# Issuing the stores of the spilled attention steps from GpSimd's queue instead of SyncE's

### What does this kernel compute?

```python
f1 = einsum('hnd,hd->hn', Xw, V[:, 0]);  f2 = einsum('hnd,hd->hn', Xw, V[:, 1])
sig = sigmoid(f1[:, :, None] + f2[:, None, :])        # 4 heads x 4096 x 4096
att = softmax(where(adj != 0, adj * sig, -inf), -1)   # local and long range: the same adj
Xa  = einsum('hij,hjd->hid', att, Xw)                 # first application
emb = mlp_block(batchnorm(Xa))
Y   = elu(einsum('hij,hjd->hid', att, emb) @ W)       # second application, the same att
x   = layernorm(x + mlp_block(Y))
out = layernorm(x @ w0 + sum_k (adj^k x) @ wk)        # three hops
```

### What was edited?

The stores of the odd steps move from SyncE's program into GpSimd's, in a loop of their own ahead of GpSimd's first batch-norm power. Each waits for both halves of its step to be masked, as before. They move the same bytes to the same place. Since GpSimd issues them, the start value that GpSimd adds to the semaphores of `reused` is no longer given to `spilled`, and the three kinds of waits on it lose that offset.

```diff
-        reused = [contracted, adj8_out, spilled,
+        reused = [contracted, adj8_out,
                   hop_evac, cast_done, hop_contracted]
...
-            def spill(it, t):
-                sp.dma_start(scores_dram[ds(it, 1), t // 2].rearrange("a p x -> p (a x)"),
-                             ring[:, t].rearrange("p h i -> p (h i)")).then_inc(spilled[t], 16)
...
             def read_adjacency(b, j, last):
...
-                    if t % 2 == 0 and (t or not isinstance(j, int) or j):
-                        before = (it, t - 1) if t else (it - 1, STEPS - 1)
-                        sp.wait_ge(masked[before[1]], 2 * before[0] + 2)
-                        spill(*before)
...
-                if last:
-                    spill(it, STEPS - 1)
...
             def read_masks(b, j, last):
...
-                    if t % 2:
-                        spill(it, t)
...
                 if t % 2:
-                    act.wait_ge(spilled[t], 16 * it + START)
+                    act.wait_ge(spilled[t], 16 * it)
...
+            def spill(it, t):
+
+                pool.wait_ge(masked[t], 2 * it + 2)
+                pool.dma_start(scores_dram[ds(it, 1), t // 2].rearrange("a p x -> p (a x)"),
+                               ring[:, t].rearrange("p h i -> p (h i)")).then_inc(spilled[t], 16)
+
+            for b in range(BLOCKS):
+                with pool.Fori(0, ITERS) as j:
+                    for t in (1, 3):
+                        spill(b * ITERS + j, t)
             bn_pow(0)
```

More of the change, by code:

```diff
@@ L403, in _ @@
             for t in (1, 3):
-                sp.wait_ge(spilled[t], 16 * APP + START)
+                sp.wait_ge(spilled[t], 16 * APP)
                 sp.wait_ge(masked[t], 2 * APP)
@@ L804, in _ @@
             act.wait_ge(coefficients_ready, 1)
-            act.wait_ge(spilled[1], 16 * APP + START)
+            act.wait_ge(spilled[1], 16 * APP)
             mlp("enc", PARAMS.index("enc_mlp_b"))
```

### What does the profiler show before the change?

One profiled execution on the slowest core, in us unless ns is written; L12 is line 12 of the kernel. 1 busy time (PEld: TensorE's weight loads), 2 busy tenths in 40 slices (PEclk: granted clock), 3 DMA queues, 4 the chain that ended last, 5 costly groups with the idle time before them and its releaser, 6 DMA issues.

```text
span 2427.8 us, 28079 instructions
## 1 busy us (share of the span) xinstructions
PE 2135.5 (88%) x10012; PEld 1080.8 (45%) x10012; DVE 1314.0 (54%) x1260; ACT 1894.0 (78%) x1006; POOL 31.9 (1%) x41
## 2 busy tenths in 40 slices
PE   6998877777778777779898999979999999999997
PEld 2333222222222222243333333334788888888886
DVE  6888876688788666666666676653111111112211
ACT  7999999989999999659898999644555555555553
POOL 0000000000000000000000000001000000000000
PEclk8999999999999999899999999989999999999999
DMA  7999644589985445168888888423333333333332
GB/s 256 354 345 339 254 173 181 207 283 339 329 320 212 177 173 199 61 234 322 317 327 339 309 330 311 187 78 139 113 91 88 97 92 91 87 90 100 107 112 84
DMA packets 181874, 500.44 MB, mean 206 GB/s; under 512 B 10912, under 2 KB 121888, under 8 KB 154304
## 3 DMA queue, kind: packets, MB, share of 16 engines
q1 hardware_dynamic: 176480, 468.31, 54.2%
q0 software_dynamic: 3328, 16.78, 2.0%
q10 hardware_dynamic: 2016, 14.68, 1.7%
HBM read 327.69 MB, written 172.03 MB: 206 GB/s over the span
## 4 chain that ended last, share of the span: by engine, by line
PE 48%; ACT 22%; issue 12%; DVE 11%; DMA 7%; ACTq 0%; SPq 0%; DVEq 0%; POOL 0%; POOLq 0%
PE psA L663 14%; PE psB L663 14%; ACT ring L735 9%; ACT ring L712 8%; DVE ring L951 7%; PE psA L528 7%; PE psB L639 5%; ACT ring L744 4%; PE psB L534 3%; DMA mask<-adj_scratch 3%; DMA adj_scratch<-mask 2%; PE psB L528 2%; DMA scores_scratch<-ring 1%; DVE hT L994 1%; DVE cexp L991 1%
## 5 line engine op out<-in xcount | busy, mean ns | idle before, releaser
L951 DVE TENSOR_TENSOR ring<-ring,mask 128x2048 f32<-128x2048 f32 x384 | 862.6, 2288 | 359.2 <-ACT ring L712 193.1
L528 PE MATMUL psA<-ring,lhs 128*64 128x512 f32 x3072 | 711.3, 609 | 214.4 <-DVE ring L951 195.6
L735 ACT ACTIVATE ring<-f_rows,f_half 128x2048 f32<-128x2048 f32 x382 | 742.3, 1989 | 32.4 <-PE psA L528 13.7
L855 ACT ACTIVATE adjr<-adj 128x2048 fp32r<-128x2048 uint8 x192 | 368.0, 1917 | 325.5 <-PE psA L663 164.8
L528 PEld LDWEIGHTS psA<-ring,lhs 128*64 128x64 f32 x3072 | 236.9, 139 | 669.1 <-issue 591.1
L712 ACT ACTIVATE ring<-ring 128x4096 f32<-128x4096 f32 x128 | 461.2, 3604 | 0.0
L663 PE MATMUL psA<-q,adjr 128*128 128x512 f32 (+1 forms) x1536 | 350.6, 390 | 0.0
L663 PE MATMUL psB<-q,adjr 128*128 128x512 f32 (+1 forms) x1536 | 350.1, 389 | 0.0
L663 PEld LDWEIGHTS psA<-q,adjr 128*128 128x128 f32 x1536 | 288.5, 188 | 60.2 <-issue 0.5
L663 PEld LDWEIGHTS psB<-q,adjr 128*128 128x128 f32 x1536 | 288.4, 188 | 59.7
L534 PE MATMUL psB<-ring,ones 128*32 128x512 f32 x2048 | 246.2, 598 | 0.0
(11 more groups left out here) (102 smaller groups left out, 745.1 us busy)
## 6 DMA issues: line engine op xcount, KB each, us to landing
scores_scratch<-ring SPq DMA_DIRECT2D x64, 2048.0 KB, 7.6
ring<-scores_scratch SPq DMA_DIRECT2D x64, 2048.0 KB, 8.5
mask<-in_adjT SPq DMA_DIRECT2D x64, 1024.0 KB, 8.4
adj<-adj_scratch SPq DMA_DIRECT2D x192, 256.0 KB, 2.6
mask<-adj_scratch SPq DMA_DIRECT2D x128, 256.0 KB, 6.7
adj_scratch<-mask SPq DMA_DIRECT2D x64, 256.0 KB, 8.7
f_rows<-f_scratch ACTq DMA_DIRECT2D x14, 1024.0 KB, 8.2
xw_scratch<-products POOLq DMA_DIRECT2D x8, 1536.0 KB, 6.7
```

The lines of the kernel that those rows point to most:

```text
L528: mm = pe.matmul(acc[D * hh:D * hh + D, at], lhs[:, t, hh * D:(hh + 1) * D], ring[:, t, hh, at], start=first, stop=last, tile_position=(0, ...
L735: act.activation(ring[:, t, hh], f1, ACT.Tanh, bias=f2_half[:, ds(j * STEPS + t, 1), 2 * q + hh], scale=0.5).then_inc(tanh_done[t], 1)
L855: act.activation(adjr[:, s].rearrange("p t x -> p (t x)"), adj8[:, s], ACT.Copy).then_inc(cast_done[s], 1)
L951: dve.tensor_tensor(ring[:, t, hh], ring[:, t, hh], m, ALU.mult).then_inc(masked[t], 1)
```

### How fast was the old version?

| quantity | value |
|---|---|
| time, median of 3 | 2430.41 us |
| time of the profiled execution, and its span | 2430.4 us, 2427.8 us |
| busy over the span | PE 2135.5, ACT 1894.0, DVE 1314.0, POOL 31.9 us |
| 120 to 220 us (block 0) | ACT 100.00 of 100 us, PE 90.11, DVE 86.02; DMA share 0.98, 342 GB/s |
| 520 to 620 us (block 2) | ACT 93.31 of 100 us, PE 79.32, DVE 90.25; DMA share 0.91, 317 GB/s |
| 820 to 930 us (block 3) | ACT 110.00 of 110 us, PE 83.22, DVE 69.91; DMA share 0.45, 173 GB/s |
| stores `scores_scratch<-ring` | 64, 2048 KB each, 7.6 us to landing (median) |
| stores `adj_scratch<-mask` | 64, 256 KB each, 8.7 us to landing (median) |
| stores `xw_scratch<-products`, from GpSimd, 1618 to 1720 us | 8, 1536 KB each, 6.7 us to landing (median); the typical issue took 0.79 us on GpSimd |

### Faster or slower?

The kernel needs nearly the same time, 0.26% more.

The changed kernel takes 2436.24 us (median of 9 runs, 2429.13 to 2438.14) against 2429.83 us of the kernel before in the same set; the ratio is 1.0026, with a 95% interval of 1.0015 to 1.0038. Run a second time beside two of the experiments it took 2433.74 us against 2428.98, ratio 1.0015 (1.0005 to 1.0025). It is slightly slower, by about 5 to 6 us. The profiled execution took 2437.09 us, with a span of 2434.4 us.

The account below looks back on a forecast made before the run. ScalarE was taken to set the pace, with 13.0 us idle ahead of its tanh; up to 5 us saved and some microseconds of new waits summed to near zero net, so 2432 us, between 2421 and 2449.

Parts of the forecast that it names:

- the side: Whole kernel: no change forecast; faster by over 0.2% with chance 0.22, within 0.2% with 0.43, slower with 0.35.
- ScalarE bounds the stage; at most 13 us can be saved: Between 18 and 960 us ScalarE sets the pace, idle only 13.0 us ahead of tanh, 5.0 us ending with a store.
- The few microseconds that the second queue was to give back: Blocks 0 and 2: byte stores and adjacency loads run beside a spill, perhaps regaining a few of the 5.0 us.
- SyncE was not late, so nothing is won by unloading it: 64 issues, 23 us in all, leave SyncE, none on the path; the store shown left 0.03 us after its mask.
- The room: Store issued at 199.13 us: 11.6 us until tanh overwrites its slot, median landing 7.6 us, some 3.5 us free.
- the order in which the bytes go hardly changes: Stores moved to GpSimd's queue: byte order claimed nearly the same, number of bytes unchanged; no separate time given.
- near zero net: Sum for the whole change: up to 5 us saved against some microseconds of new waits.
- some microseconds of new waits: Loss term of the sum, set against up to 5 us saved; a spill may land later beside other transfers.
- The strongest way to the other side: Blocks 0 and 2: shared engines stretch 32 spills about 0.7 us past their room, ScalarE waits, about 2452 us; no separate chance.

### Why was the prediction right or wrong?

The forecast was no change, 2432 us with a range of 2421 to 2449. The kernel took 2436.24 us against 2429.83, 0.26% more (0.15 to 0.38%), and 0.15% more (0.05 to 0.25%) when run again. The time lies in the range; the side, a small loss, was not the forecast one.

**Main cause of the loss.** On SyncE's queue a store went behind what was issued ahead of it and ahead of what was issued behind it. From GpSimd's queue it runs beside both, and where there is little time to spare, the store or the transfer beside it comes too late. Lining up the profiles exp by exp shows where the first application lost most of its 3.8 us (8.9 us in a second profile of the same kernel, whose numbers stand in brackets):

- At the boundary of the first two blocks, 2.7 us (3.2 us). The last store of block 0, issued 0.14 us after the first of two 1 MB loads (0.13 us in the second profile), landed 13.7 us (14.2 us) after its issue instead of 11.1, and ScalarE waited 2.54 us (3.05 us) where it had not waited. While its 2.10 MB went out, SyncE's queue moved 1.26 MB. With these two loads moved some 20 us later, and all 64 stores still on GpSimd, the store landed in 10.9 us and the wait was gone. With only four stores on GpSimd, and this one issued 0.20 us ahead of the load, SyncE's queue moved 0.24 MB meanwhile, and the store landed in 11.2 us, without a wait.
- At the second store of all, 1.2 us (2.2 us). It landed in 9.9 us instead of 7.5, and the slot was needed 7.9 to 8.8 us after the issue. In every profile with this store on GpSimd's queue ScalarE waited for it, 1.1 us or more; in the three with it on SyncE's it did not, one of which started 2.4 us early, so the wait is not the price of an early start.
- Early in block 3, 0.9 us in both. A mask read of 256 KB, issued 0.56 us ahead of the last store of block 2, landed in 12.9 us (13.2 us) instead of 7.6; VectorE waited 2.10 us for it in the first profile, the next odd stores were issued late, and ScalarE waited 0.84 us (0.79 us). With that store on SyncE's queue nothing was lost there.

At the boundary of blocks 1 and 2 the last store of block 1 landed in 14.1 us instead of 12.4, but the distance fell by 0.8 us in one profile and grew by 1.6 us in the other. It also moved, by 0.3 and 1.4 us, in two kernels that had this store on SyncE's queue, so no cost is shown there.

The waits are shown, and so is what makes them. The times follow them only in part. With the four stores that waited or made others wait put back on SyncE's queue, the first application lost only 0.8 us in the profile, yet the kernel took 2431.61 us, +0.14% (0.05 to 0.24%), no less than the changed kernel's second +0.15%. With those four alone on GpSimd's queue it lost 3.2 us, started 2.4 us earlier, and took the time of before (1.0000, 0.9991 to 1.0009). With the two loads later the ratio was 1.0008 (0.9998 to 1.0018). From the last exp on, where all these kernels run the same code, the distance to the kernel before changed by -4.6 to +2.4 us up to the last output store. Scatter of that size hides effects of this size; how the 5 to 6 us of the medians divide among the three places is not settled.

**ScalarE bounds the stage; at most 13 us can be saved.** Right, and none was. Of the 13.0 us of idle time before, some 6.5 and not 5.0 were waits for stores, since two waits that the profile names "issue" (0.68 and 0.86 us) ended with a landing store too. The wait at the head of block 2, 7.4 us before, was 6.7 us in one profile of the changed kernel and 9.1 us in the other. The few microseconds that the second queue was to give back to loads and byte stores showed in their landings (byte stores 7.7 instead of 8.7 us), not in the time, since ScalarE did not wait for them.

**SyncE was not late, so nothing is won by unloading it.** Right. The Trainium skill says in "Trainium Kernel Development and Optimization", section Key Constraints, that the queues of SyncE, ScalarE and GpSimd run on the same 16 engines and interleave, and that issuing from several of them only saves issue time; the runs agree: 64 issues left SyncE, and no run with them on GpSimd was faster than before.

**The room: 11.6 us against a landing of 7.6, some 3.5 us free.** Right in its mechanism, and the reason why the loss is so small, but thinner than forecast. The median of 7.6 us is that of all blocks; in block 0 the median landing was 8.3 us, and the store that was shown took 9.1 us. It rose to 10.1 us there, and the room shrank to 11.1 us by the later issue. Some 1.0 us was left, not 3.5; that still fits. Shown by taking the rest away: with every store issued about 2.5 us later still, the kernel took 2469.98 us, 1.7% more, with the waits in the two blocks that also load the adjacency and none in the steady part of the other two.

**The step that failed: "the order in which the bytes go hardly changes", and with it the sum "near zero net".** The sum used one store from the steady part of block 0 and the median landing. The cost lies in the exceptions. The last store of block 0 had 11.1 us to landing and 11.3 us of room before, with two 1 MB loads issued behind it, the first 0.6 us later. There the order was what kept the store in time. The term "some microseconds of new waits" measured 3.5 us in one profile and 8.3 in the other, summed over ScalarE's waits for odd slots (11.8 and 16.5 us against 8.2), with nothing gained against it.

**The strongest way to the other side: each of the 32 stores of blocks 0 and 2 late by 0.7 us, 2452 us.** It did not come. The steady stores of these blocks took 9.2 to 11.4 us, and ScalarE waited for one of them, 0.42 us in one of the two profiles; the other late ones stand at the starts and ends of blocks.

**How the engines share.** The Trainium skill, "DMA: Bandwidth & Descriptors", section Queues, rings and completion order, says that each engine goes round robin between the queues that have work, a packet at a time. The changed kernel agrees: in block 2 a store and a load issued 0.9 us apart landed within 1.3 us of each other, where one queue had landed them 3.8 us apart. With the stores on SyncE and the loads on GpSimd, issued 1.8 us later, the store was not slowed at all (6.7 us): its 2.10 MB went out in 5 us with nothing from the other queue. Round robin alone does not give that, and what decides between the two is open.

### What carries over to other kernels?

Program order on one queue was also a priority here: before a transfer moves to another queue, look for the places where it goes ahead of something large or right behind something that is needed soon, above all at stage boundaries. Compare the landings there, of both transfers and not the median, with the time until their buffers are needed. Here the stores with room to spare moved at no cost, and nothing was gained by moving them either. When the expected effect is a few microseconds, line up the same instruction in both traces through the whole kernel; the step at which the distance changes names the wait, and what moves before the changed code has run, or after its last effect, is scatter.

### What had not been expected of the hardware

At one place a few tenths of a microsecond in the issue order of two queues went with 2.5 to 3 us of landing: the store landed in 11.2 us when issued 0.20 us ahead of the load, and in 13.7 and 14.2 us when issued 0.14 and 0.13 us behind it. It is no rule. One boundary later, stores issued on GpSimd's queue 0.58 to 0.92 us ahead of the load shared the engines with it and landed in 13.9 to 14.4 us.

A transfer that moves to another queue can delay what was issued ahead of it: the mask read of 256 KB took 12.9 us instead of 7.6 when the 2 MB store 0.56 us behind it came from another queue.

A store of 2 MB from GpSimd's queue landed in 7.5 us in a quiet block, as from SyncE's; counted from its issue it showed no slower path.

The same instruction on GpSimd took 1.15 us in block 0 and 0.53 us in block 1, and 0.53 us in block 0 too when the store was issued 2.5 us later. It goes with VectorE's cast of the mask to bytes: in the changed kernel 26 of the 64 issues overlap a cast and took up to 1.15 us, and of the other 38 all but one took 0.53 us (that one 0.69). It cost nothing here.

The first exp, ahead of any store, started between 20.50 and 24.80 us in eight profiles, two of them of the same kernel (24.75 and 21.19 us). That scatter is nearly as large as the effect under study.
